# Graph layers on 8 cores: the layer norms move from VectorE to GpSimd, with a new order

## The chip, the cores and the metric

The kernel runs on the 8 cores of one Trainium2 chip, each core with its own share of the batch and with the same program. The metric is the device time in microseconds (us) of the slowest core.

## What is computed

x holds 128 graphs of 128 nodes with 256 features (float32), and adj is one 128x128 adjacency matrix for all. Four layers follow one another, each of the form x = x + layer(relu(layernorm(x))):

```python
def _layernorm(x, axis=-1, eps=1e-5):
    m = jnp.mean(x, axis=axis, keepdims=True)
    v = jnp.var(x, axis=axis, keepdims=True)
    return (x - m) / jnp.sqrt(v + eps)
# layer 0: two dense layers, each with an attention over nodes (softmax of
#          leaky_relu(f1[i] + f2[j])), elu and a residual; 256 -> 512 -> 256
# layer 1: four-headed attention of the same kind, adjacency as mask, elu
# layer 2: four-headed attention with q, k, v, bias, masked softmax, output product
# layer 3: scores (h W1)(h W2)^T, leaky_relu, mask, softmax, times h W3, relu
h = jnp.maximum(_layernorm(x, axis=-1), 0.0)
x = x + _L0_gnn_ref(h, adj, ...)
...
```

## The kernel before

Each core takes 16 graphs, in 8 units u of 2 graphs. Nodes are on the 128 partitions, so a unit's x is a tile of 128 x (2 graphs x 256 features) = 128x512 float32, which stays on the chip from its load to its store. The products of float32 data are made of three matmuls on a high and a low part (lines 416 to 418).

There are four stages: the first attention layer (the functions and semaphores named a_, m1, h1, s1, p1, v1, m2, h2, s2, p2, v2, y0), the four-headed layer 1 (b_ with l = 1, PSUM jobs 1x to 1v), layer 2 (b_ with l = 2, jobs 2x to 2y) and layer 3 (c_, jobs 3x to 3y). There is no loop over the units in the engines' programs: each of TensorE, ScalarE, VectorE and GpSimd has one list of calls written out by hand or by a planner, such as `xt(0); m1(0, 0); m1(0, 1); xt(1)`, in which all units and stages are interleaved. Each engine works strictly down its list. Semaphores between the engines say when an operand is ready. Two tables complete the order: BANK_JOBS says which PSUM bank takes which job in which turn, PAGE_TILES which of the 53 pages of SBUF (128x512 float32 each) holds which tile in which turn. A tile waits for the end of use of the tile ahead of it on its page (`room`).

A layer norm runs over three engines. There are four for each unit, 32 in all:

- VectorE makes bn_stats and bn_aggr (`stats`, lines 1030 to 1034; called by a_stats, b_stats, c_stats), which gives mean and variance in the unit's small tile stat.
- GpSimd adds epsilon and raises to the power of -0.5 (`rstd`, lines 1305 and 1307; a_rstd, b_rstd, rstd_c).
- VectorE subtracts the mean and multiplies by the root, one instruction for each of the two graphs (`normalise`, line 1039; a_normalise, b_normalise, c_normalise), into a page (axn, bxn, cxn).
- TensorE transposes that page (line 427; xt, bx, x_c); ScalarE and VectorE take relu and the high and low parts out of PSUM.

GpSimd also multiplies the softmax rows by their inverse sums (norm, line 1320; b_norm, line 1330; norm_c, line 1360), adds -1 to x (x1_less_1, line 1335) or a bias (out_bias, line 1343), each after the norm of the same x is written, and adds the high and low parts in stage 3 (c_whole, line 1355). TensorE transposes what norm, b_norm and norm_c write (p, bp, p_c, line 427 too).

On VectorE, less_max (line 1092) makes the negated row maximum of a softmax, inverse (line 1096) the reciprocal of its row sums, dots (line 1080) the two attention terms, diag (line 1087) a diagonal of one of them, folded (lines 989 to 998) the high and low parts of two products of weights (fold on TensorE, line 475). SyncE issues all loads in one order: x of units 0, 1 and 2 with a semaphore each, among the weights, and at last x of units 3 to 7 under a common semaphore, which is awaited at its full count.

Of the kernel before, what the change touches and what calls it, by code (L numbers as in the profile page):

```python
# [1414 lines left out]
```

## Time and profile before

| | us |
|---|---|
| Median of 3 runs (slowest core) | 376.64 |
| Lowest and highest of them | 374.78, 378.98 |
| The profiled execution, device time | 376.06 |
| Span of its slowest core (first to last instruction) | 374.3 |
| Spans of the 8 cores | 365.4 to 374.3 |

The profile is of one execution on its slowest core, core 4. PE is TensorE's matmuls, PEld its weight loads, DVE is VectorE, ACT ScalarE, POOL GpSimd, SP SyncE and its transfers. In a wait, an engine was idle, and the named line of the other engine ended that. Matmul ends are modelled, and neighbouring matmuls overlap. Spans on GpSimd are rough. Line numbers are those of the kernel before.

### The profile page before, as it was taken

Reading aid. Unit: us, or ns where it says so; the run is one execution under the profiler, and the core shown is the slowest. Engines: PE = TensorE matmul, PEld = TensorE weight load, DVE = VectorE, ACT = ScalarE, POOL = GpSimd, SP = SyncE. Lnnn points to the kernel's source line nnn. Section 1 sums busy time; section 2 is a strip of 40 time slices with the busy share of each in tenths; the row PEclk is TensorE's granted clock in tenths of the full one; section 3 lists DMA queues with packets and bytes.
Section 4 is the critical chain, followed back from the end, with each engine's and each line's share of the span. In section 5 each row is a group of like instructions: output and inputs, shape, how many; then the busy total and the mean of one; then the engine's idle time right before and its main releaser. Section 6 shows DMA issues by size and latency. Waiting matters only on the chain.

```text
span 374.3 us, 7656 instructions; the slowest of 8 cores (365.4 to 374.3 us)
## 1 busy us (share of the span) xinstructions
PE 334.7 (89%) x2536; PEld 304.6 (81%) x2536; DVE 290.9 (78%) x779; ACT 264.5 (71%) x776; POOL 111.3 (30%) x154
## 2 busy tenths in 40 slices
PE   7784399998998999899899899989999989999962
PEld 7673399987898889899899779889999988989751
DVE  5574789889999888999999969967975896693421
ACT  3653387649998888699974889678879779756412
POOL 2000210007025050425152523543171374353120
PEclk9999599999999999999999999989999999999968
DMA  7789000000000000000000000000000000010100
GB/s 185 197 172 279 18 3 0 2 1 2 1 2 2 2 1 2 3 0 3 0 2 1 2 3 0 3 0 3 2 0 4 2 0 30 29 58 3 56 28 30
DMA packets 10854, 10.53 MB, mean 28 GB/s; under 512 B 2240, under 2 KB 9792, under 8 KB 10816
## 3 DMA queue, kind: packets, MB, share of 16 engines
q1 hardware_dynamic: 10816, 10.04, 10.0%
q8 instruction: 21, 0.34, 0.4%
q14 instruction: 17, 0.14, 0.1%
HBM read 7.94 MB, written 2.10 MB: 27 GB/s over the span
## 4 chain that ended last, share of the span: by engine, by line
PE 48%; DVE 23%; ACT 8%; SPq 8%; issue 8%; DMA 2%; POOL 1%; DVEq 0%; POOLq 0%; ACTq 0%
PE bank L416 9%; PE bank L418 8%; PE bank L417 8%; PE bank L427 7%; DVE page L1039 5%; PE bank L604 3%; SPq L356 3%; ACT page L851 2%; PE bank L639 2%; DMA x<-in_x 2%; DVE page L1080 2%; DVE stat L1030 2%; PE bank L524 2%; SPq L349 2%; DVE page L1104 2%
## 5 line engine op out<-in xcount | busy, mean ns | idle before, releaser
L427 PE MATMUL bank<-ident,page 128*128 128x128 f32 x336 | 48.7, 283 | 22.4 <-POOL page L1320 11.3
L427 PEld LDWEIGHTS bank<-ident,page 128*128 128x128 f32 x336 | 38.8, 145 | 27.9 <-issue 26.2
L1330 POOL TENSOR_TENSOR page<-page,stat 128x512 f32<-128x512 f32 x32 | 34.3, 1075 | 61.0 <-DVE stat L1176 31.0
L416 PE MATMUL bank<-page_f32r,mlp_w_hi 128*128 128x256 f32 x128 | 37.7, 294 | 3.2 <-DVE page_f32r L1055 3.1
L1305 POOL TENSOR_TENSOR stat<-stat,eps_t 128x2 f32<-128x2 f32 x32 | 7.6, 239 | 99.7 <-DVE stat L1034 99.7
L417 PE MATMUL bank<-page_f32r,mlp_w_hi 128*128 128x256 f32 x128 | 36.2, 282 | 0.0
L418 PE MATMUL bank<-page_f32r,mlp_w_lo 128*128 128x256 f32 x128 | 36.2, 282 | 0.0
L1039 DVE TENSOR_SCALAR page<-x,stat 128x256 f32<-128x256 f32 x64 | 33.1, 569 | 3.1 <-POOL stat L1307 2.9
L1030 DVE BATCH_NORM_STATS2 stat<-x 128x6 f32<-128x256 f32 x64 | 23.7, 412 | 9.0 <-DMA x<-in_x 8.9
L416 PEld LDWEIGHTS bank<-page_f32r,mlp_w_hi 128*128 128x128 f32 x128 | 24.4, 191 | 4.3 <-DVE page_f32r L1055 3.6
L416 PE MATMUL bank<-fc_w_hi,page_f32r 128*128 128x512 f32 x64 | 26.3, 411 | 1.6 <-DVE fc_w_lo L975 1.4
L851 ACT ACTIVATE page<-bank,stat 128x128 f32<-128x128 f32 x64 | 22.6, 379 | 6.8 <-DVE stat L1171 6.8
L851 ACT ACTIVATE page<-page,stat 128x128 f32<-128x128 f32 x64 | 24.9, 408 | 0.9 <-DVE stat L1167 0.7
L1320 POOL TENSOR_TENSOR page<-page,stat 128x256 f32<-128x256 f32 x16 | 10.7, 671 | 49.2 <-DVE stat L1096 49.2
L418 PE MATMUL bank<-fc_w_hi,page_f32r 128*128 128x512 f32 x64 | 25.1, 392 | 0.0
L417 PE MATMUL bank<-fc_w_lo,page_f32r 128*128 128x512 f32 x64 | 25.0, 390 | 0.0
L417 PEld LDWEIGHTS bank<-page_f32r,mlp_w_hi 128*128 128x128 f32 x128 | 24.5, 191 | 0.1
L418 PEld LDWEIGHTS bank<-page_f32r,mlp_w_lo 128*128 128x128 f32 x128 | 24.4, 191 | 0.0
L1080 DVE SCALAR_TENSOR_TENSOR page<-page,fc_a 128x512 f32<-128x512 f32 x32 | 22.6, 741 | 2.4 <-ACT page L754 2.1
L1307 POOL TENSOR_TENSOR stat<-stat,pow_t 128x2 f32<-128x2 f32 x32 | 23.4, 731 | 2.5
L859 ACT ACTIVATE page<-bank 128x512 f32<-128x512 f32 x32 | 18.1, 602 | 2.5 <-PE bank L427 2.5
L769 ACT ACTIVATE page<-page,stat 128x128 f32<-128x128 f32 x32 | 12.7, 410 | 9.2 <-DVE stat L1092 9.2
(210 smaller groups left out, 1158.7 us busy)
## 6 DMA issues: line engine op xcount, KB each, us to landing
x<-in_x SPq DMA_DIRECT2D x8, 256.0 KB, 6.9
out<-x SPq DMA_DIRECT2D x8, 256.0 KB, 2.1
page<-in_w_mlp SPq DMA_DIRECT2D x4, 256.0 KB, 7.2
page<-in_w_fc SPq DMA_DIRECT2D x4, 256.0 KB, 6.1
fc_a<-in_a_fc SPq DMA_DIRECT2D x1, 512.0 KB, 10.0
page<-in_w_hand SPq DMA_DIRECT2D x1, 256.0 KB, 12.9
hand_a<-in_a_hand SPq DMA_DIRECT2D x1, 256.0 KB, 15.2
page<-in_w_l1T SPq DMA_DIRECT2D x1, 256.0 KB, 11.2
```

The source lines that it names most:

```text
L416: nc.tensor.matmul(psum, lhs[0], rhs[0], start=start, stop=False)
L417: nc.tensor.matmul(psum, lhs[0], rhs[1], start=False, stop=False)
L418: return nc.tensor.matmul(psum, lhs[1], rhs[0], start=False, stop=stop)
L427: last = nc.tensor.transpose(psum[:, i * P:(i + 1) * P], s, ident[:, :])
L769: last = nc.scalar.activation(z, z, ACT.Exp, bias=row_max(u)[:, g:g + 1], accum_out=row_sum(u)[:, g:g + 1])
L851: last = nc.scalar.activation(z[:, h * N:(h + 1) * N], src[:, h * N:(h + 1) * N], ACT.Exp, bias=row_max(u)[:, g * HEADS + h:g * HEADS + h ...
L859: nc.scalar.activation(tile(f"bpt{l}", u, g), bank(f"{l}p", u, g)[:, :], ACT.Copy).then_inc(J[f"{l}p"].taken, 1)
L1030: last = nc.vector.bn_stats(st[:, g, :], src[:, g, :])
L1039: last = nc.vector.tensor_scalar(xn[:, g, :], src[:, g, :], mv[:, g, 0:1], rs[:, g:g + 1], ALU.subtract, ALU.mult)
L1080: last = nc.vector.scalar_tensor_tensor(out=unused[:, 0:a.shape[2]], in0=h, scalar=1.0, in1=a[:, k, :], op0=ALU.mult, op1=ALU.mult, accum_ ...
L1307: return nc.gpsimd.tensor_tensor(rs, ve, pow_t[:, :], ALU.pow)
L1330: nc.gpsimd.tensor_tensor(z, z, spread(row_inv(u)[:, g * HEADS:(g + 1) * HEADS]), ALU.mult).then_inc(S[f"b{l}_norm"], 1)
```

## The change

`normalise` and its three callers leave VectorE's block and stand in GpSimd's, with gpsimd in place of vector. In the lists of calls a normalise now stands on GpSimd, soon behind the root that it needs. The semaphores are the same. The lists of all four engines and both tables are written anew; SyncE's program is the same, and so is the work of each engine apart from the moved instructions. BANK_JOBS and PAGE_TILES each have as many banks and pages as before.

```diff
 BANK_JOBS = (
-    "xt:0:0 h1:1:0 xt:2:0 m2:0:0 m1:3:0 h1:3:0 s1:3:0 1h:0:0 m2:2:0 m1:5:1 1f:1:0 h2:3:0 p2:2:0 v2:2:0 p2:3:0 1x:2:0 2q:1:0 p1:5:0 "
+    "xt:0:0 h1:1:0 xt:3:0 v1:1:0 h2:1:0 p1:2:0 v2:1:0 m1:5:0 1x:1:0 1s:1:0 h1:5:0 v1:4:0 m1:7:0 1s:2:0 1f:3:0 1v:2:0 h1:6:1 2p:1:0 "
...
             @block.vector
...
-                def normalise(src, xn, mv, rs):
-                    for g in range(G):
-                        last = nc.vector.tensor_scalar(xn[:, g, :], src[:, g, :], mv[:, g, 0:1], rs[:, g:g + 1], ALU.subtract, ALU.mult)
-                    return last
...
-                def a_normalise(u):
-                    dve.wait_ge(S["a_rstd"], at(u, 1, 0))
-                    room(dve, "axn", u)
-                    normalise(x[u], cols(tile("axn", u), G), mv(u), rs(u)).then_inc(S["axn_ready"], 1)
...
             @block.gpsimd
...
+                def normalise(src, xn, mv, rs):
+                    for g in range(G):
+                        last = nc.gpsimd.tensor_scalar(xn[:, g, :], src[:, g, :], mv[:, g, 0:1], rs[:, g:g + 1], ALU.subtract, ALU.mult)
+                    return last
+
+                def a_normalise(u):
+                    pool.wait_ge(S["a_rstd"], at(u, 1, 0))
+                    room(pool, "axn", u)
+                    normalise(x[u], cols(tile("axn", u), G), mv(u), rs(u)).then_inc(S["axn_ready"], 1)
+
+                def b_normalise(u, l):
+                    pool.wait_ge(S[f"b{l}_rstd"], at(u, 1, 0))
+                    room(pool, "bxn", u, l - 1)
+                    normalise(x[u], cols(tile("bxn", u, l - 1), G), mv(u), rs(u)).then_inc(S[f"b{l}_xn_ready"], 1)
...
```

Three places of the new order. First VectorE, at the start, from the diagonal of unit 0 in the first attention on. stat0, x2 and so on are of unit 0, 2 and so on; the line numbers of the changed kernel are its own (its 1031 is 1030 of before, 1082 is 1092, 1086 is 1096, 1070 is 1080). Before:

```order
L1087 TENSOR_SCALAR page38<-ident,stat0 128x128 x2
L1080 SCALAR_TENSOR_TENSOR page43,stat1<-page42,fc_a 128x512
L1080 SCALAR_TENSOR_TENSOR page44,stat1<-page42,fc_a 128x512
L1030 BN_STATS stat2<-x2 128x6 x2
...
L1030 BN_STATS stat3<-x3 128x6 x2
...
L1092 TENSOR_REDUCE stat0<-page38 128x2
L996 CAST fah_w<-bank3 128x4x2
...
L1096 RECIPROCAL stat0<-stat0 128x2
L1030 BN_STATS stat4<-x4 128x6 x2
...
L1039 TENSOR_SCALAR page46<-x2,stat2 128x256 x2
```

The same stretch of VectorE in the changed kernel:

```order
L1077 TENSOR_SCALAR page38<-ident,stat0 128x128 x2
L1070 SCALAR_TENSOR_TENSOR page43,stat1<-page42,fc_a 128x512
L1070 SCALAR_TENSOR_TENSOR page44,stat1<-page42,fc_a 128x512
L1082 TENSOR_REDUCE stat0<-page38 128x2
L1031 BN_STATS stat2<-x2 128x6 x2
...
L1086 RECIPROCAL stat0<-stat0 128x2
L1031 BN_STATS stat3<-x3 128x6 x2
...
L1031 BN_STATS stat4<-x4 128x6 x2
...
L976 TENSOR_TENSOR l1_w_lo<-page13,l1_w_hi 128x512
```

The maximum and the reciprocal of unit 0 moved ahead of the statistics of unit 3, and the norms are gone. The second place is GpSimd, from the root of unit 2 on. Before:

```order
L1307 TENSOR_TENSOR stat2<-stat2,pow_t 128x2
L1305 TENSOR_TENSOR stat3<-stat3,eps_t 128x2
L1307 TENSOR_TENSOR stat3<-stat3,pow_t 128x2
L1320 TENSOR_TENSOR page38<-page38,stat0 128x256
L1305 TENSOR_TENSOR stat4<-stat4,eps_t 128x2
L1307 TENSOR_TENSOR stat4<-stat4,pow_t 128x2
```

The same stretch of GpSimd in the changed kernel, with its line 1291 for normalise and 1316 for norm:

```order
L1283 TENSOR_TENSOR stat2<-stat2,pow_t 128x2
L1316 TENSOR_TENSOR page38<-page38,stat0 128x256
L1291 TENSOR_SCALAR page46<-x2,stat2 128x256 x2
L1281 TENSOR_TENSOR stat3<-stat3,eps_t 128x2
L1283 TENSOR_TENSOR stat3<-stat3,pow_t 128x2
L1281 TENSOR_TENSOR stat4<-stat4,eps_t 128x2
L1283 TENSOR_TENSOR stat4<-stat4,pow_t 128x2
L1291 TENSOR_SCALAR page50<-x3,stat3 128x256 x2
L1291 TENSOR_SCALAR page51<-x4,stat4 128x256 x2
```

The softmax of unit 0 stands one root earlier, and the norms of units 2, 3 and 4 are new here. The third place is TensorE behind the same softmax: page38 is the softmax of unit 0, page46 the norm of unit 2, page20 and page21 are loaded weights. Before:

```order
L509 MATMUL bank2<-page38,ones 128x256
L475 MATMUL bank3<-a_right,page11 128x8 x4
L427 MATMUL bank4<-ident,page38 128x128 x2
L475 MATMUL bank5<-page20,page21 128x256 x4
L524 MATMUL bank6<-page38,page37 128x128
...
L427 MATMUL bank0<-ident,page46 128x128 x4
L427 MATMUL bank1<-ident,page47 128x128 x4
```

In the changed kernel, from the same product with ones on (line numbers one higher):

```order
L510 MATMUL bank2<-page38,ones 128x256
L417 MATMUL bank3<-fc_w_hi,page33_f32r 128x512
...
L428 MATMUL bank4<-ident,page38 128x128 x2
L428 MATMUL bank5<-ident,page46 128x128 x4
L525 MATMUL bank6<-page38,page37 128x128
...
L476 MATMUL bank7<-page20,page21 128x256 x4
L428 MATMUL bank0<-ident,page50 128x128 x4
```

The product with ones moved ahead of twelve matmuls of 512 columns (h1(1,1)), and the transposes of unit 2 ahead of the values and of the second fold.

## Rows read from the trace of the kernel before

**Rows 1.** The page's summary: busy us of each engine (share of the span), instructions.
```profile
PE 334.7 (89%) x2536; PEld 304.6 (81%) x2536; DVE 290.9 (78%) x779; ACT 264.5 (71%) x776; POOL 111.3 (30%) x154
```

**Rows 2.** Stretches: from:to, length, PE, PEld, DVE, ACT, POOL busy, PEclk, DMA, GB/s.
```profile
25.00:50.00 25.00, 14.25 (x76) 12.31 (x74) 14.09 (x56) 8.40 (x20) 3.53 (x7) 0.80 0.49 144
50.00:125.00 75.00, 71.78 (x511) 65.32 (x510) 71.49 (x191) 59.76 (x154) 15.65 (x23) 1.00 0.01 2
125.00:250.00 125.00, 118.45 (x924) 107.90 (x924) 110.57 (x280) 100.44 (x311) 45.20 (x55) 0.99 0.00 1
250.00:350.00 100.00, 98.14 (x841) 90.73 (x841) 73.23 (x194) 76.88 (x253) 40.71 (x50) 1.00 0.05 17
350.00:374.00 24.00, 13.39 (x79) 11.17 (x75) 6.12 (x16) 5.78 (x16) 3.39 (x5) 0.80 0.07 23
```

**Rows 3.** Waits of TensorE: us in total, times, longest us.
```profile
PE bank L427 <- POOL page L1320: 11.3, 2, 10.7
PE bank L427 <- DVE page L1039: 7.3, 11, 1.9
```

**Rows 4.** Chain of waits from 28 to 50 us: start us, us, what.
```profile
31.89 7.98 DMA x<-in_x
...
40.94 0.30 DVE stat L1092
...
42.19 0.17 DVE stat L1096
...
42.43 0.62 POOL page L1320
...
43.19 0.66 PE bank L427 x2
43.84 3.21 PE bank L475 x8
47.06 0.91 PE bank L524 x8
```

**Rows 5.** VectorE in order of time: start us, us, instruction [idle before <-releaser].
```profile
30.96 0.75 DVE L1030 BATCH_NORM_STATS2 stat<-x 128x6 f32<-128x256 f32 x2
...
39.90 0.75 DVE L1030 BATCH_NORM_STATS2 stat<-x 128x6 f32<-128x256 f32 x2 [7.91 <-DMA x<-in_x]
...
45.28 0.68 DVE L1080 SCALAR_TENSOR_TENSOR page<-page,fc_a 128x512 f32<-128x512 f32 x1
```

**Rows 6.** VectorE by line and shape: busy us, mean ns | idle before.
```profile
L1039 DVE TENSOR_SCALAR page<-x,stat 128x256 f32<-128x256 f32 x64 | 33.1, 569 | 3.1 <-POOL stat L1307 2.9
...
L1080 DVE SCALAR_TENSOR_TENSOR page<-page,fc_a 128x512 f32<-128x512 f32 x32 | 22.6, 741 | 2.4 <-ACT page L754 2.1 <-issue 0.2
```

**Rows 7.** Line 1039 alone: duration in ns, shortest/median/longest.
```profile
L1039 DVE TENSOR_SCALAR page<-x,stat x64: 381/407/1428, 6.3 to 356.9; 128x256 f32<-128x256 f32 x64
```

**Rows 8.** In order of time, a pair of norms and the last norm with its neighbours.
```profile
115.75 2.64 DVE L1039 TENSOR_SCALAR page<-x,stat 128x256 f32<-128x256 f32 x4
...
355.79 0.70 POOL L1307 TENSOR_TENSOR stat<-stat,pow_t 128x2 f32<-128x2 f32 x1
...
356.52 0.74 DVE L1039 TENSOR_SCALAR page<-x,stat 128x256 f32<-128x256 f32 x2 [0.28 <-POOL stat L1307]
...
357.41 1.09 PE L427 MATMUL bank<-ident,page 128*128 128x128 f32 x4 [1.89 <-DVE page L1039]
```

**Rows 9.** GpSimd by line and shape: busy us, mean ns | idle before.
```profile
L1307 POOL TENSOR_TENSOR stat<-stat,pow_t 128x2 f32<-128x2 f32 x32 | 23.4, 731 | 2.5
L1343 POOL TENSOR_TENSOR x<-x,o_b 128x512 f32<-128x512 f32 x8 | 11.0, 1372 | 3.1 <-DVE page L1039 3.0
...
L1360 POOL TENSOR_TENSOR page<-page,stat 128x256 f32<-128x256 f32 x8 | 4.9, 614 | 15.9 <-DVE stat L1231 15.8
...
L1296 POOL MEMSET ones<- 128x128 f32 x1 | 0.2, 200 | 0.0
```

**Rows 10.** Stretch 50 to 125 us, line 1039 alone: from:to, length, VectorE busy (instructions).
```profile
50.00:125.00 75.00, 6.28 (x12) 1.00 0.01 2
```

More of the change, by code:

```diff
@@ L40 @@
+    "3h:5:0 3h:6:0 2p:7:0 3h:7:0",
 )
 PAGE_TILES = (
[53 rows of a table removed]
[53 rows of a table added]
 )
@@ L1236, in y_c @@
                                                    op0=ALU.max, op1=ALU.add).then_inc(J["3y"].taken, 1)
-                zero_folds(0); row_consts(0); a_stats(0); a_normalise(0); weight_lo(0, 0); xt_lo(0); a_stats(1); a_normalise(1); m1_lo(0, 0)
-                xt_lo(1); m1_lo(0, 1); weight_lo(0, 1); weight_lo(0, 2); m1_lo(1, 0); m1_lo(1, 1); weight_lo(0, 3); dots(0, 0, 0)
-                input_consts(0); dots(0, 0, 1); diag(0, 0); dots(1, 0, 0); a_stats(2); a_stats(3); less_max(0, 0); folded(0, 0)
@@ L1241, in _ @@
-                inverse(0, 0); a_stats(4); a_normalise(2); a_normalise(3); a_normalise(4); dots(1, 0, 1); weight_lo(0, 4); elu_u(0, 0)
-                diag(1, 0); xt_lo(2); elu_u(0, 1); elu_f(0, 0); less_max(1, 0); elu_f(0, 1); out1_lo(0, 0); inverse(1, 0); weight_lo(0, 5)
-                out1_lo(0, 1); weight_lo(0, 6); weight_lo(0, 7); weight_lo(0, 8); weight_lo(0, 9); m1_lo(2, 0); m1_lo(2, 1); xt_lo(3)
-                m2_lo(0); elu_u(1, 0); elu_u(1, 1); elu_f(1, 0); elu_f(1, 1); xt_lo(4); out1_lo(1, 0); dots(0, 1, 0); out1_lo(1, 1)
@@ new lines, in _ @@
+                weight_lo(0, 1); m1_lo(1, 0); m1_lo(1, 1); weight_lo(0, 2); weight_lo(0, 3); dots(0, 0, 0); input_consts(0); dots(0, 0, 1)
+                diag(0, 0); dots(1, 0, 0); less_max(0, 0); a_stats(2); inverse(0, 0); a_stats(3); a_stats(4); weight_lo(0, 4)
+                weight_lo(0, 5); weight_lo(0, 6); weight_lo(0, 7); xt_lo(2); elu_u(0, 0); dots(1, 0, 1); elu_f(0, 0); diag(1, 0)
+                elu_u(0, 1); out1_lo(0, 0); elu_f(0, 1); xt_lo(3); less_max(1, 0); out1_lo(0, 1); weight_lo(0, 8); weight_lo(0, 9)
@@ new lines, in _ @@
+                inverse(1, 0); folded(0, 0); folded(0, 1); m1_lo(2, 0); m1_lo(2, 1); m1_lo(3, 0); m1_lo(3, 1); m2_lo(0); elu_u(1, 0)
+                elu_u(1, 1); elu_f(1, 0); elu_f(1, 1); dots(2, 0, 0); out1_lo(1, 0); dots(0, 1, 0); out1_lo(1, 1); dots(0, 1, 1)
+                dots(2, 0, 1); diag(0, 1); diag(2, 0); m2_lo(1); dots(3, 0, 0); less_max(0, 1); dots(1, 1, 0); inverse(0, 1); dots(1, 1, 1)
+                diag(1, 1); dots(3, 0, 1); less_max(2, 0); less_max(1, 1); diag(3, 0); elu_u(0, 2); inverse(2, 0); inverse(1, 1)
@@ new lines, in _ @@
+                inverse(4, 0); elu_u(2, 2); b_inverse(0, 2, 1); elu_f(2, 2); dots(5, 0, 0); elu(1); y0(2); b_stats(1, 2); b_stats(2, 1)
+                heads_lo(0); elu_u(3, 2); elu_u(4, 0); elu_f(3, 2); elu_u(4, 1); elu_f(4, 0); elu_f(4, 1); bx_lo(2, 1); out1_lo(4, 0)
+                out1_lo(4, 1); y_l2(0); m1_lo(6, 0); y0(3); f_split(2); c_stats(0); rows_2(2); b_stats(3, 1); m1_lo(6, 1); bx_lo(1, 2)
+                dots(5, 0, 1); rows_3(2); diag(5, 0); m1_lo(7, 0); m1_lo(7, 1); v_bias(1); b_less_max(2, 0); less_max(5, 0)
@@ new lines, in _ @@
+                out1_lo(5, 0); out1_lo(5, 1); elu(3); elu_u(4, 2); heads_lo(1); elu_f(4, 2); y_l2(1); m2_lo(5); c_stats(1); y0(4)
+                b_stats(3, 2); b_stats(4, 1); b_max2(2, 0); b_max2(2, 1); dots(5, 1, 0); v_bias(2); dots(5, 1, 1); less_max(6, 0)
+                diag(5, 1); b_inverse(2, 2, 0); b_inverse(2, 2, 1); inverse(6, 0); dots(7, 0, 1); less_max(5, 1); bx_lo(4, 1); x_c_lo(0)
+                x_c_lo(1); diag(7, 0); f_split(4); bx_lo(3, 2); inverse(5, 1); rows_2(4); rows_3(4); heads_lo(2); b_less_max(4, 0)
@@ new lines, in _ @@
+                b_less_max(4, 1); y_l2(2); c_stats(2); elu_u(5, 2); v_bias(3); b_inverse(4, 1, 0); b_inverse(4, 1, 1); elu_f(5, 2)
+                elu_u(6, 0); elu_u(6, 1); y0(5); elu_f(6, 0); elu_f(6, 1); x_c_lo(2); out1_lo(6, 0); out1_lo(6, 1); b_max2(3, 0)
+                b_max2(3, 1); elu(4); b_inverse(3, 2, 0); b_stats(4, 2); b_stats(5, 1); b_inverse(3, 2, 1); m2_lo(6); less_max(7, 0)
+                inverse(7, 0); dots(6, 1, 0); bx_lo(5, 1); dots(6, 1, 1); less_max_c(0); diag(6, 1); heads_lo(3); inverse_c(0); f_split(5)
@@ new lines, in _ @@
+                diag(7, 1); less_max(7, 1); f_split(6); rows_2(6); b_max2(5, 0); inverse(7, 1); b_max2(5, 1); rows_3(6); v_bias(5)
+                b_inverse(5, 2, 0); b_inverse(5, 2, 1); b_less_max(6, 0); b_less_max(6, 1); heads_lo(4); b_inverse(6, 1, 0)
+                b_inverse(6, 1, 1); y_l2(4); c_stats(4); elu_u(7, 2); elu_f(7, 2); heads_lo(5); less_max_c(1); elu(6); inverse_c(1)
+                b_stats(6, 2); y_l2(5); y0(7); c_stats(5); b_stats(7, 1); x_c_lo(4); less_max_c(2); bx_lo(6, 2); y_c(0); less_max_c(3)
@@ L1373, in _ @@
-                b_norm(7, 1, 0); b_norm(7, 1, 1); norm_c(3); rstd_c(5); rstd_c(6); b_rstd(7, 2); norm_c(4); c_whole(5); out_bias(7)
-                c_whole(6); norm_c(5); b_norm(7, 2, 0); b_norm(7, 2, 1); norm_c(6); rstd_c(7); c_whole(7); norm_c(7)
+                a_rstd(0); a_normalise(0); a_rstd(1); a_normalise(1); a_rstd(2); norm(0, 0); a_normalise(2); a_rstd(3); a_rstd(4)
+                a_normalise(3); a_normalise(4); norm(1, 0); norm(0, 1); norm(2, 0); norm(1, 1); norm(3, 0); b_rstd(0, 1); b_normalise(0, 1)
@@ new lines, in _ @@
+                a_rstd(5); a_rstd(6); a_normalise(5); x1_less_1(0); a_normalise(6); a_rstd(7); a_normalise(7); b_norm(0, 1, 0)
+                b_norm(0, 1, 1); b_rstd(0, 2); b_rstd(1, 1); b_normalise(0, 2); b_normalise(1, 1); out_bias(0); x1_less_1(1); norm(2, 1)
+                b_norm(1, 1, 0); b_norm(1, 1, 1); b_norm(0, 2, 0); norm(3, 1); norm(4, 0); b_norm(0, 2, 1); b_rstd(1, 2); b_rstd(2, 1)
+                b_normalise(1, 2); b_normalise(2, 1); out_bias(1); x1_less_1(2); rstd_c(0); c_normalise(0); b_rstd(3, 1); b_normalise(3, 1)
```

254 lines of the change are left out of this document (126 added, 128 removed), and 128 rows, old and new, of tables (BANK_JOBS, PAGE_TILES).

## The prediction, made before the changed kernel ran

> **What bounds the kernel now.** I read the summary of the page first [rows 1]. TensorE is busy for 334.7 us of a span of 374.3 us, VectorE for 290.9, ScalarE for 264.5, GpSimd for 111.3. So TensorE is the engine to follow, and the question is where its 39.6 us of idle time lie. The table of stretches [rows 2] says: more than half are at the two ends. From 25 to 50 us TensorE is busy for 14.25 of 25 us, and in the last 24 us for 13.39. Between 50 and 350 us it is idle for 300 − (71.78 + 118.45 + 98.14) = 11.6 us only. In that same middle VectorE is nearly full for a while: 71.49 of 75 us from 50 to 125 us, while from 250 to 350 us it is at 73%.
>
> The waits of TensorE [rows 3] name the causes. The largest is one wait of 10.7 us for a softmax normalisation on GpSimd (line 1320). Next come 7.3 us in 11 waits for exactly what the change moves: the layer norms that VectorE writes on line 1039.
>
> The chain of waits [rows 4] shows that the 10.7 us are not GpSimd's doing. The chain runs from the last transfer of x (it ends at 31.89 + 7.98 = 39.87) through statistics to the row maximum on VectorE at 40.94, six small instructions of a fold, the reciprocal at 42.19, the normalisation at 42.43, and TensorE at 43.19. VectorE's own rows [rows 5] say why: statistics of unit 3 stand ahead of the row maximum of unit 0, and they wait 7.91 us for a transfer that unit 0 does not need.
>
> **The change part by part.**
>
> *1. The order at the start.* In the new order, on VectorE, less_max(0,0) stands ahead of a_stats(2), and inverse(0,0) ahead of a_stats(3), with the folds much later. Unit 2 was there when it was asked for: its statistics started at 30.96 with no wait [rows 5]. On TensorE s1(0) stands before h1(1,1). So the softmax of unit 0 needs: row maximum at about 31.0 (0.30), then the statistics of unit 2 (about 1.0, up to the end of those that began at 30.96 with 0.75 for bn_stats), with two exponentials on ScalarE beside them (they fitted between 41.24 and 42.19), reciprocal (0.17), the root of unit 2 on GpSimd (0.73 for its power, about 1.0 with the addition and the hand-overs), normalisation (0.62) [rows 4, 5, 9]. That is about 34.2 us in place of 43.05, and p(0,0) starts 9 us earlier.
>
> Not all of this is won. TensorE then does xt(2), v1(0,0) and fold(0,1) and comes to xt(3), which needs unit 3: 39.9 for the transfer, 1.04 for its statistics (39.90 to 40.94), 1.0 for the root with its hand-over, another 1.0 because a_rstd(4) is placed ahead of a_normalise(3), and 1.0 to 1.2 for the new normalisation: about 44.1. Old: TensorE resumes at 43.19 with p(0,0), fold, v1(0,0), xt(2) still to do. New: it resumes at 44.1 with these behind it. The first three are worth 0.66 + 3.21 + 0.91 / 2 = 4.3 us [rows 4] and the four transposes of xt(2) twice the time of the two of p(0,0) at most, say 0.5: 4.8 us. Gain on TensorE: 4.8 − 0.9 = 3.9 us. VectorE, which is full from here on, comes to the work behind these statistics and norms at about 42.1 (two times 1.04 after 39.9) and not at 45.28 [rows 5], 3.2 us earlier, but has about 1 us of fold still ahead (most of the time between 40.94 and 42.19): 2.2 to 3.2 us. I take 3.0, with ends of 1.5 and 5 (the fold and values ran at a lower clock behind the long wait, part of which a shorter one may spare: the granted clock was 0.80 over 25 to 50 us, 1.00 afterwards [rows 2]).
>
> *2. VectorE loses 64 instructions.* They are 33.1 us of its time [rows 6], 1.03 us for each of 32 pairs. Their lengths differ much: the shortest took 381 ns, the longest 1428 ns [rows 7], and the pair at 356.52 took 0.74 us together, with GpSimd idle beside it, where four at 115.75 took 2.64 us [rows 8]. So 33.1 − 32 × 0.74 = 9.4 us were lost inside the instructions. All of it leaves VectorE.
>
> *3. GpSimd gains 64 instructions,* subtract and multiply with two scalars per partition on 128x256. The trace has none of this kind. From below: GpSimd took 0.20 us only to write 128x128 (line 1296) [rows 9], so an instruction that reads and writes twice as much costs at least that. From above: a two-input operation on 128x512 takes 1.37 us at worst (line 1343), and if each of the two steps were a pass of its own over 256 columns, that is the price of one instruction. The nearest row is line 1360, two inputs on 128x256, 0.61 us; the new one reads a single tensor, so I take 0.5. Sum: 64 × 0.5 = 32 us (13 to 88), and GpSimd goes from 111 to about 143 us, 38% of the span: it has room. A layer norm then takes 2 × 0.5 on GpSimd, behind the root with no change of engine, where VectorE took 0.74 with one: the distance from root to TensorE grows from 0.92 us (356.49 to 357.41) [rows 8] to about 1.2.
>
> For the choice of engine the Trainium skill (GPSIMD Engine Reference, Engine selection) speaks against this change: elementwise work on a tile belongs on VectorE, and GpSimd is about line rate only with one input. By its section on cycle accounting, some 1.8 cycles per element at 1.2 GHz, 256 elements would be an estimated 0.38 us before overhead. No row here shows it.
>
> *4. What the neighbours pay.* Other VectorE instructions with inputs in SBUF stretch a little too: line 1080 has a mean of 741 ns, and 0.68 us with GpSimd idle [rows 5, 6], 0.06 × 32 = 1.9 us in all of its 22.6. With GpSimd's old 111 us that is 8%; with 32 us more it grows by some 2.5% of the instructions of that sort: 0.6 us if it is this line alone, 6 us if it were all of the 258 us left; I take 3. VectorE: 290.9 − 33.1 + 3 = about 261 us.
>
> The Trainium skill (SBUF — State Buffer, Who interferes with whom) has a rule for this: GpSimd and VectorE share one port pair, and a VectorE instruction with two SBUF inputs, or in a mode that uses both ports, is blocked for a whole GpSimd instruction. The stretch from 381 to 1428 ns agrees. By it the move takes away one party to the contention and gives the other more.
>
> *5. The middle.* Of the 7.3 us of waits for line 1039, 1.9 are in the tail [rows 3, 8]. The other 5.4 in 10 waits are there partly since VectorE is late with the norm (four instructions took 2.64 us at 115.75 [rows 8]). In the new kernel TensorE waits for GpSimd there, which is rarely behind, but the norm itself takes longer and the norms of two streams follow one another. I give back half: 2.7 us (0 to 5). From 50 to 125 us, where VectorE is busy for 71.49 of 75 us, 6.28 us of line 1039 go [rows 2, 10]; TensorE is idle for 3.2 us there, so VectorE's relief cannot bring more than that: 1.3 us (0 to 3). From 250 us on TensorE is at 98% and nothing comes back.
>
> *6. The tail.* x_c(7) to y_c(7) are in the same order in both, and the chain passes through the last norm: +0.3 to +0.5 us by part 3, up to +2.0 by its upper end. I take +0.4. The norms of units 0 and 1 at the very start pay the same 0.3 us each at most, which the bounds take in.
>
> **Sum.** −3.0 − 2.7 − 1.3 + 0.4 = −6.6 us. The profiled execution took 376.06 us, with 374.3 us of span and 1.8 us around it; the median of the three runs is 376.64, so it stands for them. 376.06 − 6.6 = 369.5 us, a ratio of 0.982. The ends of the terms give −5 − 5 − 3 + 0.3 = −12.7 (363.4) and −1.5 + 0.5 = −1.0 (375.1). A change within 1% could hardly be told from none here.
>
> **The rivals.**
>
> *A. More comes back: the chain was VectorE all along.* From 50 to 250 us VectorE is at (71.49 + 110.57) / 200 = 91%. If half of the 33.1 us of line 1039 were on the path, TensorE would use up nearly all of its 11.6 us of idle time in the middle: −10 − 4 + 0.5, 362.5 us. Against it: TensorE was 95 to 98% busy there, and cannot go below its work.
>
> *B. No change: another stall takes the place.* A whole new order on four engines need not fit as well as the old one. For it: TensorE's idle time in the middle is already only 4%, so a few new waits of 1 us on a late operand undo parts 1 and 5. Two of them can be named: the norm of unit 1 in stage 1 and that of unit 0 in stage 2 now follow each other on GpSimd ahead of out_bias and the softmax normalisations, 2.0 us in place of none in that queue. With 3 us of such waits on top of a gain of 3.6: 375.5 us.
>
> *C. Slower: GpSimd's queue.* If one instruction costs 1.37 us, the upper bound, a layer norm takes 2.7 us where it took 1.03. The 10 waits of the middle grow by 1.7 us each, 17 us, the tail and the start by 4; less the 3 us of the start. Softmax normalisations queue behind them too. 376 + 17 + 4 − 3 = about 394 us; at 1.0 us per instruction it is 10 × 0.97 + 2 − 4 = +8, 384 us. It decides from about 0.8 us per instruction on, where loss and gain cancel. For it: nothing in the trace shows this operation; two steps and two scalars may be dear, as the power of two elements per partition is at 0.73 us [rows 9]. Against it: the plain operation with 256 columns took 0.61 us.
>
> **How the numbers follow.** Forecast, 364 to 373 us: 0.55. Rival A, 362.5: 0.12. Rival B, 375.5: 0.19. Rival C, 384 and more: 0.14. The range holds the forecast, most of A and B and the low end of C: 362 to 379. Faster by over 1% (below 372.9): 0.55 less a little at its upper end, plus A, 0.65. Within 1%: B and that little, 0.19. Slower by over 1% (above 380.4): 0.16, C and the worst of B.
>
> **What would show it.** Step 1 is right if the wait for the softmax normalisation near 33 to 43 us is gone and a shorter one, for the norm of unit 3 until about 44 us, stands there. Step 2: VectorE busy for about 261 us. Step 3: the new GpSimd line at about 0.5 us each, 143 us in all; at 0.8 or more the prediction fails. Step 4: the dots (line 1080 of before) a little longer in the mean. Step 5: fewer than 5 us of TensorE waits for the new line between 50 and 350 us. Step 6: root to TensorE in the last norm 1.2 us. A stall of several us in the middle on any other line would mean B.

## The result, and the profile after

The changed kernel took 417.42 us (median of 4 runs, 416.72 to 417.81), the kernel before 375.71 us on the same chip. The ratio is 1.109, with a 95% interval of 1.102 to 1.117: slower by 11%, where 369.5 us and a range of 362 to 379 were forecast. It is the way of rival C, and worse than its 394 us.

The page's summary of the changed kernel, to set against [rows 1]:

```profile
span 415.6 us, 7659 instructions; the slowest of 8 cores (409.5 to 415.6 us)
PE 352.7 (85%) x2536; PEld 318.9 (77%) x2536; DVE 267.1 (64%) x715; ACT 267.6 (64%) x776; POOL 200.8 (48%) x218
```

Its stretches, with the columns of [rows 2]:

```profile
25.00:50.00 25.00, 20.14 (x100) 17.12 (x99) 19.17 (x58) 12.78 (x29) 12.77 (x13) 0.86 0.37 114
50.00:125.00 75.00, 65.19 (x452) 58.88 (x450) 60.37 (x167) 53.40 (x136) 30.45 (x32) 0.98 0.01 1
125.00:250.00 125.00, 113.22 (x821) 103.55 (x822) 87.45 (x236) 90.87 (x280) 64.00 (x66) 0.92 0.00 1
250.00:350.00 100.00, 90.03 (x752) 82.64 (x752) 68.73 (x170) 74.11 (x235) 62.57 (x67) 0.98 0.01 4
350.00:416.00 66.00, 46.13 (x317) 39.94 (x315) 21.32 (x52) 25.83 (x82) 22.76 (x25) 0.84 0.09 29
```

The waits of TensorE (total us, times, longest), to set against [rows 3], and the new line by itself, as line 1039 in [rows 7]:

```profile
PE bank L428 <- POOL page L1291: 37.3, 18, 5.6
PE bank L428 <- POOL page L1326: 5.9, 10, 1.4
...
PE bank L428 <- POOL page L1316: 2.3, 2, 1.1
```

```profile
L1291 POOL TENSOR_SCALAR page<-x,stat x64: 1217/1227/2619, 6.1 to 395.2; 128x256 f32<-128x256 f32 x64
```

VectorE lost its 64 instructions as foreseen (715 in place of 779). GpSimd does not spend half a microsecond on one but 1.22 at best and 1.37 in the mean (87.3 us in all), and 37.3 us of TensorE's time now end on that line. GpSimd is not full: it is busy for 48% of the span. What matters is how long one layer norm takes once its input is there. Two stretches of GpSimd in order of time show it, each followed by TensorE's row:

```profile
153.71 0.20 POOL L1281 TENSOR_TENSOR stat<-stat,eps_t 128x2 f32<-128x2 f32 x1 [4.12 <-DVE stat L1035]
...
155.62 5.52 POOL L1291 TENSOR_SCALAR page<-x,stat 128x256 f32<-128x256 f32 x4
...
393.13 0.71 POOL L1283 TENSOR_TENSOR stat<-stat,pow_t 128x2 f32<-128x2 f32 x1
393.95 2.43 POOL L1291 TENSOR_SCALAR page<-x,stat 128x256 f32<-128x256 f32 x2
```

```profile
161.28 2.79 PE L428 MATMUL bank<-ident,page 128*128 128x128 f32 x12 [3.50 <-POOL page L1291]
...
396.52 1.09 PE L428 MATMUL bank<-ident,page 128*128 128x128 f32 x4 [5.55 <-POOL page L1291]
```

At 155.62 two norms come due together. On VectorE such a four cost 2.64 us [rows 8], here 5.52. At the very end the last norm takes 2.43 us in place of 0.74, and nothing stands beside it.

The span grew by 415.6 − 374.3 = 41.3 us. TensorE's idle time went from 39.6 to 62.9 us, +23.3. The other +18.0 us is TensorE busy for longer with the same 2536 matmuls (334.7 to 352.7). That goes with the granted clock: its mean on this core was 0.926 against 0.968 before, and busy time times clock is 326.6 against 324.0. The profiled execution of before had its second die (cores 4 to 7) slightly slower than the first, but cores 0 to 3 of both profiles show the same change: their median span went from 369.1 to 411.4 us, their median clock from 0.979 to 0.939. The clock was low behind the longest waits. One matmul of the same line and shape ahead of the wait of 3.50 us at 161.28, and one behind it:

```profile
156.06 0.28 PE L419 MATMUL bank<-page_f32r,mlp_w_lo 128*128 128x256 f32 x1
...
164.94 0.41 PE L419 MATMUL bank<-page_f32r,mlp_w_lo 128*128 128x256 f32 x1
```

The mean granted clock was 0.67 over the 10 us from 160 (part of it at the lower of its two levels, 1.2 GHz, the rest at 2.4), and 1.00 from 170 to 180. It was 0.66 over the 10 us from 40 and over those from 230, behind waits of 3.40 and 2.81 us, and 1.00 where the only long wait was of 1.4 or 1.6 us (300 to 310, 340 to 350). So it is not the idle time of a stretch alone: from 50 to 125 us TensorE is idle for 9.8 us with the clock at 0.98, from 125 to 250 us for 11.8 us with the clock at 0.92. The loss has two parts, the waits and a lower clock behind the longest of them.

### The profile page after: what moved, and what is told of

Read it like the earlier page. It is cut to its first block, busy times and chain, and to the rows that moved or that the text cites. A ratio compares the mean times of both kernels' runs of the same rounds, so it can differ in the third digit from the quotient of the medians.

```text
span 415.6 us, 7659 instructions; the slowest of 8 cores (409.5 to 415.6 us)
## 1 busy us (share of the span) xinstructions
PE 352.7 (85%) x2536; PEld 318.9 (77%) x2536; DVE 267.1 (64%) x715; ACT 267.6 (64%) x776; POOL 200.8 (48%) x218
## 4 chain that ended last, share of the span: by engine, by line
PE 38%; POOL 21%; ACT 14%; DVE 14%; issue 9%; DMA 1%; POOLq 0%; SPq 0%; ACTq 0%; DVEq 0%
POOL page L1291 14%; PE bank L417 7%; PE bank L418 7%; PE bank L419 7%; PE bank L428 6%; ACT page L852 4%; POOL stat L1283 3%; DVE page L1070 2%; DVE stat L1031 2%; PE bank L640 2%; DMA page<-in_w_mlp 1%; POOL stat L1281 1%; ACT page L860 1%; PE bank L627 1%; PE bank L525 1%
## 5 line engine op out<-in xcount | busy, mean ns | idle before, releaser
L428 PE MATMUL bank<-ident,page 128*128 128x128 f32 x336 | 55.2, 303 | 49.6 <-POOL page L1291 37.3
L1291 POOL TENSOR_SCALAR page<-x,stat 128x256 f32<-128x256 f32 x64 | 87.3, 1374 | 1.5
L428 PEld LDWEIGHTS bank<-ident,page 128*128 128x128 f32 x336 | 42.0, 155 | 59.0 <-issue 56.0
L417 PE MATMUL bank<-page_f32r,mlp_w_hi 128*128 128x256 f32 x128 | 39.7, 310 | 3.5 <-DVE page_f32r L1045 3.2
L418 PE MATMUL bank<-page_f32r,mlp_w_hi 128*128 128x256 f32 x128 | 38.0, 297 | 0.0
L419 PE MATMUL bank<-page_f32r,mlp_w_lo 128*128 128x256 f32 x128 | 38.0, 297 | 0.0
L1316 POOL TENSOR_TENSOR page<-page,stat 128x256 f32<-128x256 f32 x16 | 10.9, 684 | 48.1 <-DVE stat L1086 48.0
L417 PEld LDWEIGHTS bank<-page_f32r,mlp_w_hi 128*128 128x128 f32 x128 | 26.8, 209 | 4.5 <-DVE page_f32r L1045 3.8
L418 PEld LDWEIGHTS bank<-page_f32r,mlp_w_hi 128*128 128x128 f32 x128 | 26.6, 208 | 0.1
L1130 DVE SCALAR_TENSOR_TENSOR page_f32r<-bank,page_f32r 128x512 fp32r<-128x512 f32 x16 | 10.9, 688 | 24.2 <-ACT page_f32r L819 24.2
L419 PEld LDWEIGHTS bank<-page_f32r,mlp_w_lo 128*128 128x128 f32 x128 | 26.4, 206 | 0.0
L819 ACT ACTIVATE page_f32r<-bank 128x512 fp32r<-128x512 f32 x16 | 9.5, 596 | 24.9 <-PE bank L428 24.9
L852 ACT ACTIVATE page<-page,stat 128x128 f32<-128x128 f32 x64 | 24.9, 401 | 0.6 <-DVE stat L1152 0.5
## 6 DMA issues: line engine op xcount, KB each, us to landing
page<-in_w_hand SPq DMA_DIRECT2D x1, 256.0 KB, 10.4
```

The source lines that it names most:

```text
L417: nc.tensor.matmul(psum, lhs[0], rhs[0], start=start, stop=False)
L418: nc.tensor.matmul(psum, lhs[0], rhs[1], start=False, stop=False)
L419: return nc.tensor.matmul(psum, lhs[1], rhs[0], start=False, stop=stop)
L428: last = nc.tensor.transpose(psum[:, i * P:(i + 1) * P], s, ident[:, :])
L852: last = nc.scalar.activation(z[:, h * N:(h + 1) * N], src[:, h * N:(h + 1) * N], ACT.Exp, bias=row_max(u)[:, g * HEADS + h:g * HEADS + h ...
L1130: nc.vector.scalar_tensor_tensor(out=tile(f"bin{l}", u, 1), in0=bank(f"{l}x", u)[:, :], scalar=0.0, in1=tile(f"bin{l}", u, 0), op0=ALU.max ...
```

## The experiments

All ratios are against the kernel before on the same chip in the same job; brackets hold 95% intervals. The runs are from several chips, so differences between two of them in us are rough.

**e1 and e2: the two halves of the change.** e1 takes the new lists and tables and lets VectorE write the norms again, in its list two calls behind the statistics (units 0 and 1 at the start and the last norm right behind them). e2 takes the old lists and tables and moves the norms to GpSimd, behind their roots.

```diff
 e1, VectorE:  a_stats(3); + a_normalise(2); a_stats(4); weight_lo(0, 4); + a_normalise(3); ...
 e2, VectorE:  - a_normalise(2); a_normalise(3); a_normalise(4)
 e2, GpSimd:   a_rstd(2); + a_normalise(2); a_rstd(3); + a_normalise(3); norm(0, 0)
```

> The new lists and tables, but the layer norms back on VectorE, each two calls behind its statistics. Theory 1 (the price of the GpSimd instruction, 1.22 us at least where 0.5 was assumed, is the loss): the time falls from 417 to 366 to 378 us. Theory 2 (the new order is itself worse and brings new stalls): it stays above 395 us. Theory 3 (GpSimd and VectorE block one another): as theory 1, since the contention goes too; the next runs tell these two apart.

> The old lists and tables, with each layer norm on GpSimd right behind its root. Theory 1: 400 to 430 us, since 18 or more norms are waited for by TensorE at 1.7 us more each. Theory 2: 372 to 382 us, since the order is the old one. Theory 3: as theory 1, but then VectorE's own lines (dots, diagonals, elu) must grow by over 10 us in all.

Measured: e1 399.85 us, 1.066 [1.062, 1.071]; e2 428.67 us, 1.142 [1.137, 1.146]. In e2, with no new order at all, moving the norms right behind their roots costs 14%, more than the change. Its waits of TensorE, and the longest of the second line by itself:

```profile
PE bank L427 <- POOL page L1291: 26.4, 12, 3.7
PE bank L427 <- POOL page L1316: 26.1, 7, 9.8
```

```profile
45.67 0.66 PE L427 MATMUL bank<-ident,page 128*128 128x128 f32 x2 [9.76 <-POOL page L1316]
```

The second line is the softmax normalisation, which did not change. The wait of 9.8 us at 45.67 is the old one of 10.7 us at the start [rows 3, 4]. The other six, 26.1 − 9.8 = 16.3 us, are 0.6 us before (11.3 − 10.7): there the normalisation queues behind layer norms. Against this placement the new order was worth 428.67 − 417.42 = 11 us: the waits for softmax rows are 2.3 us in place of 26.1, at 10.9 us more of waits for the norms.

e1 stays above 395 us, which was named beforehand as the sign that the new order is itself worse. It is weakened by my placement of the norms, which follows a rule and no plan:

```profile
PE bank L428 <- DVE page L1040: 10.8, 4, 5.7
```

But before, TensorE waited 7.3 us for these norms, so the placement shows only 3.5 of the 24 us as waits for them. TensorE's idle time grew by 13.0 us (397.7 − 345.1 against 39.6), its busy time by 10.4. So e1 speaks for a loss in the new order itself, of a size that it cannot give.

**e3, e5 and e10: the changed kernel at other prices.** The instruction writes 64 (e3) or 32 (e10) of the 256 columns, or is an addition on 16 columns (e5). The other columns of the norm are left out, and GpSimd sets five pages to zero at the start.

```diff
-  last = nc.gpsimd.tensor_scalar(xn[:, g, :], src[:, g, :], mv[:, g, 0:1], ...)
+  last = nc.gpsimd.tensor_scalar(xn[:, g, 0:64], src[:, g, 0:64], mv[:, g, 0:1], ...)
```

> The changed kernel, whose layer norms write only the first 64 of 256 columns (the other three quarters of the norm are left out; five pages are set to zero at the start instead). Theory 1: one instruction costs about 0.4 to 0.5 us, as the prediction had assumed for the whole, and the time is 364 to 374 us, near the predicted 369.5. Theory 2: above 400 us. A value between, 380 to 395, would say that price and order share the loss.

> The changed kernel, whose layer norms are replaced by additions on 16 columns that cost about 0.25 us each (subtraction and scaling are left out, and most columns keep what the page held). Theory 1, the price alone: the two points so far (1.37 us: 417.4, 0.74 us: 388.7) lie on a line with 0.71 us lost for each us of GpSimd time, which gives 366 us here, 10 us below the old kernel. Theory 2, the new order has stalls of its own beside the price: the line bends and the time stays at 376 to 386 us, not below the old kernel.

> The changed kernel with GpSimd's subtract and multiply on 32 of the 256 columns (the rest of xn is left out), which by the earlier widths (572 ns at 64 columns, 1217 at 256) should be about 0.47 us, near the 0.5 us that the prediction assumed. Theory 1 (the price is the only thing that was wrong, and the sum of the prediction holds at its own price): 369 to 373 us. Theory 2 (steps 1 and 5 failed too, since the new order alone has other stalls): on the line through the three widths run so far, 382 to 386 us.

The line in each (shortest/median/longest ns), in the order e3, e10, e5:

```profile
L1293 POOL TENSOR_SCALAR page<-x,stat x64: 572/587/1793, 6.2 to 370.4; 128x64 f32<-128x64 f32 x64
```

```profile
L1293 POOL TENSOR_SCALAR page<-x,stat x64: 466/477/1604, 7.3 to 364.9; 128x32 f32<-128x32 f32 x64
```

```profile
L1293 POOL TENSOR_TENSOR page<-x x64: 210/218/762, 7.2 to 360.3; 128x16 f32<-128x16 f32 x64
```

| | mean us of one | kernel, us | ratio |
|---|---|---|---|
| e5 | 0.29 | 380.64 | 1.015 [1.009, 1.020] |
| e10 | 0.61 | 385.82 | 1.029 [1.021, 1.036] |
| e3 | 0.74 | 388.67 | 1.030 [1.025, 1.035] |
| as changed | 1.37 | 417.42 | 1.109 [1.102, 1.117] |

Two things follow. The price matters: from e3 to the whole kernel it is 28.7 us for 0.63 us, 45 us for each us of price, and about 18 between e5 and e3 (12 by the ratios), so the curve bends upwards. And the price is not all. At 0.61 us, hardly more than the 0.5 that I had assumed, it is 386 and not 370: the lower of the two outcomes named for e10 was missed, and 382 to 386 us, the sign of a further loss in the order, was met, as was 376 to 386 us in e5. Even nearly free norms leave the new order 1.5% slower than the kernel before.

Where is that loss? If it were new waits, TensorE's idle time would be larger. The summaries of e5 and e10 (spans 378.9 and 383.8 us):

```profile
PE 340.8 (90%) x2536; PEld 308.3 (81%) x2536; DVE 272.7 (72%) x715; ACT 265.8 (70%) x776; POOL 135.1 (36%) x223
```

```profile
PE 344.1 (90%) x2536; PEld 311.2 (81%) x2536; DVE 273.1 (71%) x715; ACT 266.2 (69%) x776; POOL 154.7 (40%) x223
```

TensorE's idle time is 38.1 us in e5 and 39.7 in e10, and 39.6 before: it did not grow. Its busy time did, by 6.1 and 9.4 us, at mean clocks of 0.959 and 0.955 in place of 0.968, which accounts for 3 and 5 us of that. The idle time has moved, though. In e5 the start is 4.6 us ahead (TensorE busy for 18.85 us from 25 to 50 us, where it was 14.25), and the tail gives time back (TensorE in order of time):

```profile
348.86 0.63 PE L428 MATMUL bank<-ident,page 128*128 128x128 f32 x4 [1.42 <-POOL page L1328]
...
360.64 0.63 PE L428 MATMUL bank<-ident,page 128*128 128x128 f32 x4 [3.47 <-POOL page L1293]
```

Before, the last of these waits was 1.89 us [rows 8], although the norm in e5 costs next to nothing: less other work is left for the end. So that wait is one of the order, not of the price.

**e6: what makes the instruction dear.** In layer 0 the instruction has two steps with constants, in layer 1 one step with a scalar per partition, in layer 2 it is as changed but on 128 columns at a time, and in layer 3 it is a pair of two-input operations on 128x512.

```diff
+ a: tensor_scalar(xn[:, g, :], x[u][:, g, :], 0.0, 1.0, ALU.subtract, ALU.mult)
+ b, l = 1: tensor_scalar(xn[:, g, :], x[u][:, g, :], rs(u)[:, g:g + 1], None, ALU.mult)
+ b, l = 2: tensor_scalar(xn[:, g, r], x[u][:, g, r], mv(u)[:, g, 0:1], rs(u)[:, g:g + 1], ...)
```

> The changed kernel with another form of the instruction in each stage, to see what makes it dear. First stage: the two steps with constants in place of the scalars per partition (the norm is left out). Layer 1: one step, the multiplication, with a scalar per partition (the mean is left out). Layer 2: the full norm in pieces of 128 columns. Layer 3: two tensor_tensor instructions on 128x512 with broadcast operands. If the two scalars are the price: 0.5, 0.8, and 1.1 us for one instruction each. If the two steps are: 1.2, 0.6 and 0.8 us. The pieces of 128 columns should take 0.79 us by the line through 0.572 (64 columns) and 1.217 us (256); the pair of tensor_tensor 2.2 to 2.5 us together, no cheaper than the 2.43 us of now.

GpSimd by line and shape (busy us, mean ns):

```profile
L1313 POOL TENSOR_SCALAR page<-x,stat 128x128 f32<-128x128 f32 x32 | 29.9, 942 | 0.3
...
L1299 POOL TENSOR_SCALAR page<-x 128x256 f32<-128x256 f32 x16 | 18.5, 1176 | 0.3
L1308 POOL TENSOR_SCALAR page<-x,stat 128x256 f32<-128x256 f32 x16 | 16.2, 1018 | 0.2
...
L1323 POOL TENSOR_TENSOR page<-page,stat 128x512 f32<-128x512 f32 x8 | 9.3, 1162 | 0.6
```

The kernel took 408.24 us in a single run. Neither expectation was met: no single part makes the price. The medians (in the same order 0.79, 1.08, 0.92 and 1.04 us) say that one step less saves 0.3 us of 1.23 and constants 0.15. With the widths of e3 and e10 the whole form is 0.48, 0.59, 0.79 and 1.23 us at 32, 64, 128 and 256 columns: about 0.37 us and 3.4 ns for each column. A second input is not the dear thing here, as I had reasoned: the two two-input operations of layer 3 do both graphs in 2 × 1.04 us, less than the 2 × 1.23 of the instruction as changed. With one step this kind of instruction is still 0.92 us, where a multiplication of two tensors on as many columns takes 0.61 [rows 9].

**e4 and e8: the start alone.** e4 moves three calls of the old kernel: less_max(0,0) and inverse(0,0) ahead of the statistics of units 2 and 3, norm(0,0) ahead of a_rstd(3). e8 does this and also loads x of units 3 and 4 ahead, each with a semaphore of its own, and moves the second fold on TensorE, the fold's parts on VectorE and two weights on ScalarE behind work of the first units. No norm changes its engine.

```diff
-        x_loaded = [sem(f"x{u}_loaded") for u in range(3)]
+        x_loaded = [sem(f"x{u}_loaded") for u in range(5)]
...
                     load_x(2)
+                    load_x(3)
+                    load_x(4)
                     for i in range(5, len(w_plan)):
```

> The old kernel with three calls moved: on VectorE less_max(0,0) ahead of a_stats(2) and inverse(0,0) ahead of a_stats(3), on GpSimd norm(0,0) ahead of a_rstd(3). The step of the prediction on the start says -3.0 us (-1.5 to -5) for the whole new start; without the new order of TensorE the transposes of unit 2 still come last, so -2 to -4 us, a ratio of 0.990 to 0.995. The rival says that VectorE, full from 50 to 125 us, gives nothing back: 0.998 to 1.002.

> The old kernel with its start mended: x of units 3 and 4 are loaded right behind that of unit 2 under semaphores of their own, row maximum and reciprocal of unit 0 stand ahead of the statistics of units 2 and 3, two weight splits on ScalarE behind the exponentials, and the second fold behind the first transposes. If the 10.7 us of TensorE's first stall are held by the late x of unit 3 alone: -4 to -7 us (ratio 0.982 to 0.989). If VectorE, 95% busy from 50 to 125 us, swallows what the start gains: -1 to +1 us.

e4: 375.44 us, 0.998 [0.995, 1.001]. The wait of 10.7 us is gone, and others stand there (TensorE, 30 to 50 us, of core 2, where x of unit 3 came at 41.5 us):

```profile
PE bank L427 <- POOL page L1321: 3.1, 1, 3.1
PE bank L509 <- DVE page L1087: 2.5, 1, 2.5
PE bank L475 <- DMA page<-in_w_1T: 2.5, 1, 2.5
PE bank L427 <- DVE page L1039: 1.2, 2, 1.0
```

Of 10.7 us, 9.3 are back under other names, one of them a transfer. e8: 370.55 us, 0.989 [0.985, 0.993]. Its other moved calls were not tried without the loads, but the traces point to the loads. In e4 VectorE still waits for x of unit 3 on seven of the eight cores, 1.0 to 7.0 us; in e8 no core waits more than 0.7 us for any x. It also drew the cores together: in its six runs the longest and the shortest span lie 1.7 to 4.6 us apart, in those of the kernel before in the same job 4.1 us or more, and 8.9 in its profile (365.4 to 374.3). The wait of 10.7 us that the prediction starts from is that of core 4, the slowest; on the other seven cores the same wait was 2.8 to 8.8 us, and the core with 2.8 was the fastest.

**e7: the norms of layer 3 alone** on GpSimd, 8 of 32, in the old order.

```diff
 VectorE:  c_stats(0); - c_normalise(0)
 GpSimd:   rstd_c(0); + c_normalise(0)
```

> The old kernel with only the 8 norms of layer 3 on GpSimd, each right behind its root. Theory 1 with an even price of 53/32 = 1.65 us for each norm, as the old order with all norms on GpSimd lost 53 us: +13 us, 389 us. If a norm costs only where TensorE waits for it, and TensorE was 98% busy from 250 to 350 us with other units' work ahead of it: +2 to +5 us, 378 to 381 us, of which 1.7 in the tail.

384.04 us, 1.023 [1.017, 1.029]: a quarter of the norms costs 8.6 us by the ratio, over 1 us each. Its line took 1296 ns in the mean. So the loss is not in layer 0 or in the start alone.

**e9: VectorE's relief without GpSimd's load.** The old kernel, in which VectorE's own norm covers 16 columns.

> The kernel before, with its lists and tables, in which VectorE writes only 16 of the 256 columns of each layer norm (its 64 instructions on line 1039); the rest of xn keeps what the page held. GpSimd gains nothing. It leaves out 15/16 of the subtract-and-multiply work, and shows the most that taking this work off VectorE can bring in the old order. VectorE should be busy for about 270 us. My present theory (TensorE is the bound, the relief of VectorE brings no more than the waits for line 1039 behind it, steps 2 and 5 of the prediction): 369 to 374 us. Rival A of the prediction (VectorE was on the path all along): 365 us or less. If nothing comes back at all: 375 to 377 us.

370.97 us, 0.989 [0.982, 0.996]. As a test it is weaker than I had meant, as this line shows against [rows 6, 7]:

```profile
L1039 DVE TENSOR_SCALAR page<-x,stat 128x16 f32<-128x16 f32 x64 | 25.7, 456 | 3.7 <-POOL stat L1309 3.6
```

Only 7.4 us of the 33.1 went. The rest of an instruction with 16 columns is not its elements: the median is 0.29 us, and stretches make up 25.7 − 64 × 0.29 = 7 us, as many as before (33.1 − 64 × 0.407 = 7). TensorE's waits for line 1039 went from 7.3 to 3.7 us, and its wait for the softmax of unit 0 was 7.8 us in this profile in place of 10.7, which the edit does not touch: on the cores of the kernel before it was anything from 2.8 to 10.7 us. So the gain of 1.1% fits step 5 in sign, and cannot be divided further.

**e11 and e12: three norms, in two places.** Both are e8 with the norms of units 5, 6 and 7 of layer 0 on GpSimd. In e11 each stands behind its root, in e12 all three behind the softmax of unit 3, where GpSimd was idle.

```diff
- e11: a_rstd(5); a_normalise(5); norm(2, 0); ...; a_rstd(7); a_normalise(7); norm(3, 0)
+ e12: a_rstd(5); norm(2, 0); ...; a_rstd(7); norm(3, 0); a_normalise(5); a_normalise(6); a_normalise(7)
```

> The kernel of the moved loads (e8_loads_ahead) in which three of the 32 layer norms, those of units 5, 6 and 7 in the first attention, are written by GpSimd right behind their roots, in a stretch where VectorE is full and TensorE does not need them for long. Complete computation. If a norm moved with slack ahead of it pays through VectorE's relief (3 x 1.03 us of VectorE): 368 to 370.5 us, below e8. If the relief of VectorE is worth nothing and GpSimd's longer time is hidden: 370.5 to 371.5, the same as e8. If GpSimd's 2.6 us per norm delays the softmax norms behind it: over 372 us.

> As e11, with one difference in GpSimd's list: the three norms of units 5, 6 and 7 stand behind the softmax norm of unit 3, norm(3,0), in the stretch from about 88 to 98 us in which GpSimd is idle in e8 and at whose end (99.8 us) TensorE transposes them. Complete computation. Theory (what made e11 slow is the queue: in e11 the softmax norms of units 2 and 3 stand behind the layer norms of units 5 and 7, and TensorE waits 2.05 and 3.5 us for them): those two waits are gone, and the time is that of e8 within 0.5%, 369 to 372 us, with up to 2 us less if VectorE's relief in this full stretch pays. Rival (GpSimd's work beside VectorE costs by itself, whatever stands behind it): 374 us or more, with longer VectorE instructions between 88 and 96 us and no wait of TensorE for GpSimd there.

e11: 376.25 us, 1.003 [1.000, 1.005]. e12: 370.61 us, 0.986 [0.982, 0.990]. One after the other, GpSimd and then TensorE in e11:

```profile
81.72 2.43 POOL L1317 TENSOR_SCALAR page<-x,stat 128x256 f32<-128x256 f32 x2
84.11 0.61 POOL L1332 TENSOR_TENSOR page<-page,stat 128x256 f32<-128x256 f32 x1
...
92.37 2.91 POOL L1317 TENSOR_SCALAR page<-x,stat 128x256 f32<-128x256 f32 x2
95.25 0.61 POOL L1332 TENSOR_TENSOR page<-page,stat 128x256 f32<-128x256 f32 x1
```

```profile
84.87 0.41 PE L429 MATMUL bank<-ident,page 128*128 128x128 f32 x2 [2.05 <-POOL page L1332]
...
96.00 1.51 PE L429 MATMUL bank<-ident,page 128*128 128x128 f32 x6 [3.53 <-POOL page L1332]
```

Nobody waits for line 1317 here. TensorE waits for the softmax that stands behind it, 5.6 us in two waits, and that is what separates e11 from e12. Now the stretch of 12 us with the three norms in e12, and the one that answers to it in e8 (columns as in [rows 2]):

```profile
86.00:98.00 12.00, 12.00 (x77) 10.31 (x76) 11.43 (x24) 10.70 (x32) 12.00 (x8) 1.00 0.00 1
```

```profile
88.00:100.00 12.00, 12.00 (x77) 10.36 (x76) 12.00 (x29) 10.42 (x32) 1.33 (x2) 1.00 0.00 1
```

TensorE has no gap in either, and starts 77 matmuls in both. VectorE has five instructions fewer in e12, GpSimd is full. The relief of VectorE by these three norms brings nothing that shows, since TensorE had no gap to close there: e12 and e8 are level (370.61 and 370.55 us, on two chips). Both beat the kernel before and the changed one.

## Why the prediction was wrong

*Step 3 failed, and carries most of the error.* I took 0.5 us for an operation that the trace did not show, between ends of 0.20 and 1.37, from the row that looked nearest. It was 1.37 in the mean; that this is the upper end to the digit is a coincidence, as that end was the price of another operation. The row that I took (two inputs, 0.61 us) was near in width, but of another kind, and e6 shows that neither the second step nor the scalars alone make up the difference. By the ratios, 0.982 was forecast; e10 at nearly the assumed price is 1.029, and the change at the true price 1.109. So about five eighths of the error are the price, and the rest is there near 0.5 us too. Against "GpSimd has room" the room was true (48% busy) and did not matter. The choice of engine that the Trainium skill states (GPSIMD Engine Reference, Engine selection), elementwise work on VectorE, was right here by a factor of three in the medians, 0.407 against 1.227 us. The best case of 1.8 cycles per element in its section Elementwise — side-by-side cycle accounting, 0.38 us by estimate, was not what this instruction does, since its slope is 3.4 ns for each column.

*The sum has no term for TensorE's own busy time.* It prices waits, and leaves the matmuls as long as they were, without a reason. They took 18.0 us more in the changed kernel and 9.4 us more in e10.

*Rival C was the mechanism, but too small.* It gave 394 us at 1.37 us. It foresaw longer waits for the norms and softmax rows queued behind them, which e11 and e12 show by themselves. It let 10 waits in the middle grow by 17 us. From 50 to 350 us they are now

```profile
PE bank L428 <- POOL page L1291: 23.8, 13, 3.5
```

where 5.4 us stood, so 18.4 us more: that term was nearly right. What it lacked is the 18.0 us of TensorE's busy time. Its break-even of 0.8 us for each instruction was wrong as well, as e10 at 0.61 us is 2.9% slower than before.

*Step 1 held as a picture, not as a gain.* In the changed kernel TensorE's waits between 34 and 50 us are these:

```profile
37.49 0.41 PE L428 MATMUL bank<-ident,page 128*128 128x128 f32 x2 [1.13 <-POOL page L1316]
41.30 1.09 PE L428 MATMUL bank<-ident,page 128*128 128x128 f32 x4 [3.40 <-POOL page L1291]
```

The softmax of unit 0 is there early, and a shorter wait for a layer norm follows. It is that of unit 2, not of unit 3, since GpSimd took 3.83 us for its two instructions:

```profile
37.33 3.83 POOL L1291 TENSOR_SCALAR page<-x,stat 128x256 f32<-128x256 f32 x2
```

In e5, with norms that cost next to nothing, the picture is the forecast one, the wait for unit 3 until 42.90 us (forecast: about 44.1):

```profile
42.90 1.09 PE L428 MATMUL bank<-ident,page 128*128 128x128 f32 x4 [4.94 <-POOL page L1293]
```

TensorE was busy for 20.14 us of the stretch from 25 to 50 us in the changed kernel and 18.85 in e5, where it was 14.25. But e4 shows no gain of the reordered softmax that can be told from none (0.998), and in e5 the lead is lost again by the end. The step closed its sum near 50 us and did not ask what the next units wait for.

*Step 2:* the 64 instructions left VectorE as foreseen, but its busy time is 267.1 us, where 261 was forecast. *Step 4 had the wrong cause.* The neighbours take 267.1 − (290.9 − 33.1) = 9.3 us more in the changed kernel where I said 3. The load on GpSimd is not what brings it: e2, with all norms on GpSimd and the old order, has 261.4 us (3.6 more), while e5, whose norms cost GpSimd 17.2 us in all, has 272.7. Nor are the dots of line 1080 longer, the sign that I had named: 742 ns in the mean in the changed kernel (its line 1070), 741 before. What the new order puts side by side to make it so is not known.

*Step 5 failed.* TensorE's idle time from 50 to 350 us was to fall below 11.6 us; it is 300 − (65.19 + 113.22 + 90.03) = 31.6. Its sign, under 5 us of waits for the new line in that stretch, was met at the assumed price (3.3 us in e10), but the idle time there was still 14.8 us. In e12 the relief of VectorE by three norms is worth nothing in the stretch where VectorE was fullest. *Step 6:* the last norm takes 2.43 us and not 0.74; from the end of its root to TensorE it is 396.52 − 393.84 = 2.7 us, where I said 1.2.

What stays open: why TensorE is busy for 6 us longer in e5, of which its clock accounts for half, and how much of e1's loss is the order and how much the placement of its norms, as no second placement was tried. Nor was a kernel run that holds the clock fixed, so that the 18 us of slower matmuls are read from clock and busy time, and not separated by an experiment.

## What to carry to other kernels

Before an operation moves to an engine on which the trace has never shown it, measure that one instruction, or let the forecast stand on the upper bound: GpSimd's busy share of 48% said nothing here of how long TensorE waits for it. Ask what is queued behind the moved instruction on the new engine; the same three norms cost 5.6 us in one place and nothing in another. And relief of an engine was worth nothing where no wait ended on it (e12). A stall behind a transfer was not removed by the order of the work around it (e4); with the transfers moved ahead as well, it gave 1.1% (e8).
